# Four transformer layers on eight cores: first modulations on all partitions, FC1 reordered, keys by selecting, a split first stage

## Chip, cores and metric

One Trainium2 chip, all 8 cores, one launch. The time is the device time of the slowest core in microseconds (us). The cores don't talk to each other: each reads its inputs from DRAM and writes its own 256 rows of the output.

## What is computed

Four layers of the same form on x of shape (2, 1024, 288), with 16 heads of 18 channels and an MLP of 1152. `c` is a condition vector per batch; it gives six vectors of 288 a layer (shift, scale, gate, twice). Cut to what matters:

```python
mods = silu(c) @ ada_w + ada_b                       # six vectors of 288
sh1, sc1, g1, sh2, sc2, g2 = split(mods, 6)
h = layernorm(x) * (1 + sc1) + sh1                   # layer 2 has a norm weight and bias too
q, k, v = split_heads(h @ w_qkv + b_qkv)             # 16 heads of 18
x = x + g1 * (attention(q, k, v) @ w_proj + b_proj)
h = layernorm(x) * (1 + sc2) + sh2
x = x + g2 * (gelu(h @ w_fc1 + b_fc1) @ w_fc2 + b_fc2)
# layers 1, 2, 4: softmax over the tokens of the sequence, for each head
#   attn = softmax(einsum('bhqd,bhkd->bhqk', q, k) / sqrt(18))
# layer 3: softmax over the 16 heads, within each token
#   attn = softmax(einsum('nthd,ntkd->nthk', q, k) / sqrt(18))
```

## The kernel before

**Tiling.** Cores 0 to 3 hold the first batch, cores 4 to 7 the second. Each core computes all 1024 tokens of its batch (in an order of its own) through layers 1 to 3, and in layer 4 only its own 256 tokens as queries, against all 1024 keys. Text counts layers from 1, the code from 0: `l == CROSS` (2) is layer 3, the cross layer, `l == LAST` (3) is layer 4. Tokens lie on 128 partitions in eight tiles; the MLP runs in two halves of four tiles (`HALVES`), in the last layer in one of two tiles. Each large fp32 product is split in high and low parts and runs as several products (`product`, L1555). An fp32 product shows as two matmul records.

**Start.** SP issues the loads in a hand-written order: the condition, the first third of the condition weights (`load_ada(0)`, 648 KB), the two halves of x (576 KB each), then `spread_mods(0, 0)`: it waits until ScalarE has copied the modulations out of PSUM (`copy_mods`), stores them in DRAM and loads them back broadcast over all partitions; behind that stand the QKV weights. TensorE computes the modulations in `condition(0, 0)`: twelve products of 32 output rows and 144 columns, four side by side in the four row groups of bank 7. VectorE computes the statistics of all eight tiles, waits for the loaded modulations, then norms half 0, splits the QKV weights (ScalarE the high parts, L985, VectorE the low) and makes the low parts of half 0 (L1265 and L1269) before the first product.

**MLP.** `apply_norm` (L1238, L1245) writes the normed rows H, `transpose_h` turns them, ScalarE and VectorE make high and low parts, then FC1 runs nine chunks of 128 hidden channels a half (`FC`), in banks 6 and 7 by turns. ScalarE applies gelu (L1140) once chunk i is there and, from chunk 2 on, once `hid_lo` of chunk i - 2 is done; TensorE starts chunk i only after gelu i - 2. `low_hidden` (VectorE, L1464) computes `hid_lo`; it stands behind the norms of both halves. After the fifth chunk TensorE turns the second half's H (`SECOND`). The layer's residual rows of half 1 are added and normed meanwhile: scales (L1204 and following), then L1238 and L1245. FC2 (L1912 to L1914) needs `hid_lo` of all nine chunks. `keep_awake(bank, n)` (L1528) issues idle products ahead of the transposes. GpSimd finishes the next layer's modulations in `finish_mods` (L798 to L806) as soon as they are loaded: four operations for layer 2, one for the others.

**Cross layer.** Its QKV product comes out transposed in seven chunks of up to 126 rows (`C_HEADS` = 7 heads; values are rows 0 to 287, queries follow, then keys). ScalarE and VectorE copy each chunk to a `stage` tile; SP stores all seven (3456 KB) in DRAM; GpSimd loads them back (L866) as `c_v`, `c_q`, `c_k`, in which four groups of 32 partitions hold four quarters of the tokens: 18 channels and 8 mask rows each, keys last and in two parts. TensorE turns the values into token order (`turn_values`, four rounds in banks 6 and 7), then runs the score products for the maxima (L1661), which VectorE reduces.

**Last layer.** Four stages of four heads. A stage needs the row maxima of its scores first: `q_last` and `k_stack` pairs are loaded (SP, `load_pair`, L649), TensorE makes the products (L1764), VectorE reduces each unit of 1024 keys (L1398), negates and splits (L1401, L1408, L1410), and a DMA puts the negated maxima as extra rows in `q_last` (`load_neg`; L701 on SP, L1103 on ScalarE). Then turns follow, one for a key tile: score products (L1804), exponentials (L1121), products with the values (L1818, four heads side by side). `PASSES` and `aux_plan` set which maxima products run within which turn: a stage is a pass of eight turns of two units (two heads each), 32 turns in all; the next stage's maxima run inside the turns.

## Time and profile before

| | us |
| --- | --- |
| median of 3 runs | 1031.57 |
| lowest, highest | 1026.26, 1032.56 |
| profiled execution | 1029.29 |
| its span on the slowest core (core 3) | 1027.5 |
| spans of the eight cores | 1011.9 to 1027.5 |
| TensorE busy, slowest core | 902.1 (88%) |
| VectorE busy | 659.9 (64%) |
| ScalarE busy | 514.8 (50%) |
| GpSimd busy | 232.6 (23%) |

Busy shares are means over stages with different limits. What an edit is worth is read where it stands: which wait ends last there. PE is TensorE's matmuls, PEld its weight loads, DVE VectorE, ACT ScalarE, POOL GpSimd, SP the engine that issues most DMAs; SPq and ACTq are their issuing. The granted clock is TensorE's, 1 being 2.4 GHz and 0.5 being 1.2 GHz.

### The profile page before, as it was taken

How to read it: one execution, taken by the hardware profiler on the slowest of the kernel's cores; microseconds unless marked ns; L12 is line 12 of the kernel's file. 1: busy time of each engine (PE TensorE's matmuls, PEld its weight loads, DVE VectorE, ACT ScalarE, POOL GpSimd, SP SyncE). 2: the span in 40 equal slices, each digit the busy share in tenths (PEclk: the TensorE clock that was granted, in tenths of full speed). 3: DMA queues.
4: the chain of work that ended last, by engine and by line, in shares of the span. 5: the costliest groups of instructions: out<-in, count | busy, mean ns of one | idle time of the engine just before them, and what ended most of it. 6: DMA issues, size and time to landing. Idle time of an engine off the chain costs nothing.

```text
span 1027.5 us, 15243 instructions; the slowest of 8 cores (1011.9 to 1027.5 us)
## 1 busy us (share of the span) xinstructions
PE 902.1 (88%) x6078; PEld 502.9 (49%) x6078; DVE 659.9 (64%) x1084; ACT 514.8 (50%) x906; POOL 232.6 (23%) x240
## 2 busy tenths in 40 slices
PE   1889999999879998999999989995579889986967
PEld 1642222222658872212222278884568778862336
DVE  4568998992673776879998185651343565666723
ACT  1434678888342353468877934511124053343753
POOL 3124850000020032770000000002485000012680
PEclk9989999999989998999999999998559999986988
DMA  7375411000500056421100063009621400134410
GB/s 171 60 220 142 115 53 54 17 2 1 149 35 1 10 135 187 110 84 61 38 1 1 2 161 42 1 15 197 102 86 35 111 35 1 17 115 146 114 48 12
DMA packets 34354, 74.19 MB, mean 72 GB/s; under 512 B 6221, under 2 KB 10521, under 8 KB 34284
## 3 DMA queue, kind: packets, MB, share of 16 engines
q1 hardware_dynamic: 27708, 55.33, 20.1%
q0 software_dynamic: 6528, 17.88, 7.8%
q8 instruction: 48, 0.79, 0.3%
q14 instruction: 22, 0.18, 0.1%
q10 hardware_dynamic: 48, 0.01, 0.0%
HBM read 55.58 MB, written 16.31 MB: 70 GB/s over the span
## 4 chain that ended last, share of the span: by engine, by line
PE 64%; DVE 18%; DMA 8%; SPq 3%; issue 3%; ACT 3%; POOL 1%; ACTq 0%; DVEq 0%; POOLq 0%
PE ps L1555 15%; PE ps L1818 12%; PE ps L1804 12%; DVE maxima L1398 7%; PE ps L1764 7%; PE ps L1912 3%; PE ps L1914 3%; PE ps L1913 3%; DMA c_q<-heads_scratch 2%; PE ps L1541 2%; PE ps L1678 2%; DMA k_stack<-parts_scratch 1%; DMA q_stack<-neg_parts 1%; DVE hT_lo L1265 1%; DMA raw<-w_qkv 1%
## 5 line engine op out<-in xcount | busy, mean ns | idle before, releaser
L1398 DVE TENSOR_REDUCE maxima<-ps 128x2 f32<-128x1024 f32 x288 | 340.4, 1221 | 65.5 <-PE ps L1764 64.9
L1121 ACT ACTIVATE prob<-ps 128x512 f32<-128x512 f32 x576 | 313.6, 601 | 136.8 <-PE ps L1804 134.9
L1818 PE MATMUL ps<-prob,V 128*32 128x512 f32 (+1 forms) x1280 | 176.7, 569 | 1.6 <-ACT prob L1121 1.4
L1804 PE MATMUL ps<-q_stack,k_stack 118*128 118x512 bf16 x512 | 159.1, 388 | 8.5 <-DMA q_stack<-neg_parts 6.9
L1804 PEld LDWEIGHTS ps<-q_stack,k_stack 118*128 118x128 bf16 x512 | 36.4, 97 | 149.9 <-ACT prob L1121 118.6
L1764 PE MATMUL ps<-k_stack,q_stack 54*128 54x512 bf16 x608 | 96.3, 388 | 5.7 <-DVE H L1431 1.2
L1140 ACT ACTIVATE hid<-ps 128x512 f32<-128x512 f32 (+1 forms) x63 | 35.8, 568 | 88.3 <-PE ps L1555 76.3
L1912 PE MATMUL ps<-w_hi,hid_hi 128*128 128x288 f32 x234 | 71.3, 305 | 0.0
L1914 PE MATMUL ps<-w_lo,hid_hi 128*128 128x288 f32 x234 | 69.0, 295 | 0.0
L1913 PE MATMUL ps<-w_hi,hid_lo 128*128 128x288 f32 x234 | 69.0, 295 | 0.0
L1464 DVE TENSOR_TENSOR hid_lo<-hid,hid_hi 128x512 fp32r<-128x512 f32 (+1 forms) x63 | 40.8, 651 | 34.4 <-ACT hid_hi L1145 34.3
L1764 PEld LDWEIGHTS ps<-k_stack,q_stack 54*128 54x128 bf16 x608 | 24.0, 93 | 77.8 <-issue 30.1
L1555 PE MATMUL ps<-hT_hi,w_hi 128*128 128x512 f32 (+1 forms) x126 | 50.1, 398 | 13.3 <-ACT hid L1140 8.0
L1007 ACT CAST hT_hi<-ps 128x512 fp32r<-128x512 f32 (+1 forms) x40 | 21.1, 568 | 77.7 <-PE ps L1541 77.5
L1338 DVE TENSOR_TENSOR x<-x,ps 128x288 f32<-128x288 f32 x50 | 21.9, 452 | 58.6 <-PE ps L1915 50.9
L1818 PEld LDWEIGHTS ps<-prob,V 128*32 128x32 f32 x1280 | 27.5, 108 | 62.9 <-ACT prob L1121 43.2
L1541 PE MATMUL ps<-ident,H 128*128 128x128 f32 (+1 forms) x228 | 33.3, 305 | 26.0 <-DVE H L1245 26.0
L1555 PE MATMUL ps<-hT_lo,w_hi 128*128 128x512 f32 (+1 forms) x126 | 48.6, 386 | 0.0
L1555 PE MATMUL ps<-hT_hi,w_lo 128*128 128x512 f32 (+1 forms) x126 | 48.4, 384 | 0.0
L798 POOL TENSOR_SCALAR mods<-mods 128x576 f32<-128x576 f32 x2 | 3.4, 1706 | 196.2 <-DMA mods<-mods_scratch 196.2
L776 POOL TENSOR_TENSOR w_lo<-raw,w_hi 128x768 fp32r<-128x768 f32 (+1 forms) x24 | 46.0, 1916 | 2.0
L843 POOL DMA_DIRECT2D k_stack<-parts x6 | 3.5, 586 | 189.4 <-ACT parts L1068 189.4
(182 smaller groups left out, 1537.4 us busy)
## 6 DMA issues: line engine op xcount, KB each, us to landing
k_stack<-parts_scratch SPq DMA_DIRECT2D x42, 216.0 KB
q_stack<-parts_scratch SPq DMA_DIRECT2D x28, 216.0 KB
ada_tile<-ada_w SPq DMA_DIRECT2D x3, 1944.0 KB
raw<-w_fc POOLq DMA_DIRECT2D x12, 432.0 KB, 3.9
parts_scratch<-parts SPq DMA_DIRECT2D x16, 288.0 KB
raw<-w_fc POOLq DMA_DIRECT2D x12, 384.0 KB, 3.7
raw<-w_qkv SPq DMA_DIRECT2D x8, 432.0 KB, 12.5
heads_scratch<-stage SPq DMA_DIRECT2D x6, 504.0 KB
```

Source lines behind the costliest of these rows:

```text
L776: nc.gpsimd.tensor_tensor(lo, src, hi.bitcast(F32), ALU.subtract).then_inc(pool_chain, 1)
L1121: nc.scalar.activation(prob[:, turn % 2, k], ps[:, score_bank(l, u)], ACT.Exp, scale=ATTN_SCALE).then_inc(exp_done, 1)
L1398: nc.vector.reduce_max(dst, ps[:, bank:bank + 2], AX_X).then_inc(aux_free, 1)
L1464: nc.vector.tensor_tensor(hid_lo[:, i % FC, 0:width], hid[:, i % 2, 0:width], hid_hi[:, i % FC, 0:width].bitcast(F32), ALU.subtract).then_ ...
L1541: ins = nc.tensor.transpose(dst, src, ident[:])
L1555: ins = nc.tensor.matmul(dst, s, m, start=(n == 0), stop=(n == len(stationary) - 1))
L1764: ins = nc.tensor.matmul(ps[:, bank + j], q_of(l, r, h0 + j, slice(t * P, (t + 1) * P)), k_stack[r, h0 + j, half * HALF:(half + 1) * HALF] ...
L1804: ins = nc.tensor.matmul(ps[:, score_bank(l, u), j * width:(j + 1) * width], k_stack[0:SROWS, head, kc * P:(kc + 1) * P], q_of(l, slice(0, ...
L1818: ins = nc.tensor.matmul(ps[TILE_HEADS * j:TILE_HEADS * (j + 1), 7, 0:width], V[:, kc, head * VW:head * VW + TILE_HEADS], prob[:, turn % 2 ...
L1912: nc.tensor.matmul(bank, hid_hi[:, c, cols], w2_hi[:, c], start=(c == 0), stop=False)
L1913: nc.tensor.matmul(bank, hid_lo[:, c, cols], w2_hi[:, c], start=False, stop=False)
L1914: nc.tensor.matmul(bank, hid_hi[:, c, cols], w2_lo[:, c], start=False, stop=False)
```

## The change

1. **Layer 1's first modulations.** Shift and scale are computed by six products whose weights are the condition copied to 128 columns (`c_full`), so each lands on all partitions, in banks 7 and 6. ScalarE copies the shift, VectorE adds one to the scale. The store and the broadcast load go. Half 0 of x is loaded ahead of the condition weights, half 1 behind them; half 1's statistics move behind `low_parts` of half 0.
2. **FC1.** Banks are swapped (`fc1_bank`: 7 first). Chunk 0 waits for four residual rows of the layer, chunk 1 for all. `keep_awake(4, 6)` goes. `low_hidden(0)` and `(1)` stand between the second half's norms. `finish_mods` waits for the ninth FC1 chunk.
3. **Keys of the cross layer.** Only values and queries go by DRAM (five stores, 2304 KB). Each head's keys are selected from the staged chunks by an fp32 product with a shifted identity (`selector`): 64 products of 126 (or fewer) rows, 32 output rows and 256 columns, in eight units in the eight banks; VectorE adds the mask (`k_mask`) and writes `c_k`. The key loads and the key masks' loads go. The values turn in four rounds over two sets of four banks.
4. **The last layer's first stage** is split in two passes of two heads: 40 turns instead of 32, of which the first 16 have one unit, and four maxima units stand before the first turn instead of eight.

```diff
         return []
     if l == LAST:
-        return [(s, range(GH), 0, OWN) for s in range(STAGES[l])]
+        return [(0, (0, 1), 0, OWN), (0, (2, 3), 0, OWN)] + [(s, range(GH), 0, OWN) for s in range(1, STAGES[l])]
...
+def pass_heads(l, p):
+    stage, parts_, _, _ = PASSES[l][p]
+    if l == LAST:
+        return stage * STAGE_HEADS[l] + parts_[0], len(parts_)
+    return stage * STAGE_HEADS[l], STAGE_HEADS[l]
...
-C_LOADS = [(0, 0, NH), (1, 0, NH), (2, 0, 10), (2, 10, NH)]
+C_STORES = -(-2 * NH // C_HEADS)
+K_UNITS = NH // 2
+K_BANKS = (6, 7, 0, 1, 2, 3, 4, 5)
...
-def c_last(what, h1):
-    return (what * NH + h1 - 1) // C_HEADS
+def c_last(what):
+    return ((what + 1) * NH - 1) // C_HEADS
...
+def k_slot(head):
+    return divmod(2 * NH + head, C_HEADS)
...
-                n = 2 if p == 0 and kc < 4 else 1
+                n = 1
...
+def fc1_bank(i):
+    return 7 - i % 2
...
             sp.dma_start(cT[0:SADA], cond).then_inc(cond_loaded, 16)
             x_rows = x_in.rearrange("(p t) d -> p t d", t=TT)
+            sp.dma_start(x[:, 0:HT], x_rows[:, 0:HT]).then_inc(x_loaded[0], 16)
             load_ada(0)
-            for half in range(2):
-                sp.dma_start(x[:, half * HT:(half + 1) * HT], x_rows[:, half * HT:(half + 1) * HT]).then_inc(x_loaded[half], 16)
-            spread_mods(0, 0)
+            sp.dma_start(x[:, HT:TT], x_rows[:, HT:TT]).then_inc(x_loaded[1], 16)
             load_qkv_weights(0)
             load_ada(0, 1)
...
-                    for w, tile in enumerate((c_k, c_q)):
-                        sp.dma_start(tile[rows], masks_dram[w].unsqueeze(1).broadcast_to([MASKS, NH, QUARTER])).then_inc(c_masks_loaded, 16)
-                for e in range(C_CHUNKS):
+                    sp.dma_start(c_q[rows], masks_dram[1].unsqueeze(1).broadcast_to([MASKS, NH, QUARTER])).then_inc(c_masks_loaded, 16)
+                for e in range(C_STORES):
...
                     sp.wait_ge(c_half1_staged, e + 1)
                     r0 = C_HEADS * HD * e
-                    sp.dma_start(qkv_dram[r0:r0 + C_ROWS[e]], stage[e][0:C_ROWS[e]]).then_inc(c_stored[e], 16)
+                    rows = min(C_ROWS[e], 2 * NH * HD - r0)
+                    sp.dma_start(qkv_dram[r0:r0 + rows], stage[e][0:rows]).then_inc(c_stored[e], 16)
...
-                tiles_, n = (c_v, c_q, c_k), 0
                 source = qkv_dram.rearrange("(h d) n -> d h n", d=HD)
-                for what, h0, h1 in C_LOADS:
-                    while n <= c_last(what, h1):
-                        pool.wait_ge(c_stored[n], 16)
-                        n += 1
+                for what, tile in enumerate((c_v, c_q)):
+                    for e in range(0 if what == 0 else c_last(what - 1) + 1, c_last(what) + 1):
+                        pool.wait_ge(c_stored[e], 16)
                     for g in range(GROUP):
-                        pool.dma_start(tiles_[what][TILE_HEADS * g:TILE_HEADS * g + HD, h0:h1],
-                                       source[:, what * NH + h0:what * NH + h1, g * QUARTER:(g + 1) * QUARTER]).then_inc(c_loaded[what], 16)
-                pool.wait_ge(c_loaded[2], 32 * GROUP)
+                        pool.dma_start(tile[TILE_HEADS * g:TILE_HEADS * g + HD],
+                                       source[:, what * NH:(what + 1) * NH, g * QUARTER:(g + 1) * QUARTER]).then_inc(c_loaded[what], 16)
+                pool.wait_ge(c_loaded[1], 16 * GROUP)
+                pool.wait_ge(c_keys_ready, K_UNITS)
...
                 if l + 1 < L:
+                    pool.wait_ge(fc1_ready, before("fc", l) + FC)
                     finish_mods(l + 1)
...
-                act.wait_ge(ada_ready, mod_count(l, i))
+                act.wait_ge(ada_ready, mod_count(l, i) + 1)
                 nc.scalar.copy(ada_rows[:, c0 // 4:c1 // 4], ps[:, 7, c0 // 4:c1 // 4]).then_inc(mods_copied, 1)
-            copy_mods(0, 0)
+            act.wait_ge(ada_ready, 1)
+            nc.scalar.copy(mods[:, 0, 0], ps[:, 7, 0:D]).then_inc(shift_copied, 1)
...
-                    g0, b0 = 2 * (r // 2), r % 2 * GB // 2
+                    bank = 4 * (r % 2)
                     act.wait_ge(c_turned_ready, r + 1)
-                    dst = cross_v[:, g0 * GB * VW:(g0 + 2) * GB * VW].rearrange("p (g b c) -> p g b c", g=2, c=VW)[:, :, b0:b0 + GB // 2, 0:HD]
-                    nc.scalar.copy(dst, ps[:, 6:8, 0:GB // 2 * HD].rearrange("p g (b c) -> p g b c", c=HD)).then_inc(c_values_done, 1)
-                for e in range(C_CHUNKS):
+                    dst = cross_v[:, 0:BLOCKS * VW].rearrange("p (g b c) -> p g b c", g=GROUP, c=VW)[:, :, GB // ROUNDS * r:GB // ROUNDS * (r + 1), 0:HD]
+                    nc.scalar.copy(dst, ps[:, bank:bank + GROUP, 0:GB // ROUNDS * HD].rearrange("p g (b c) -> p g b c", c=HD)).then_inc(c_values_done, 1)
+                for e in range(C_STORES):
...
+            nc.vector.tensor_copy(c_full[0:SADA + 1], c_silu[0:SADA + 1].unsqueeze(2).broadcast_to([SADA + 1, 3, P])).then_inc(c_full_ready, 1)
             widen_condition()
...
+                nc.vector.memset(selector[:], 0.0).then_inc(dve_chain, 1)
+                nc.vector.reduce_max(k_mask[:], ident[:].rearrange("p (g r) -> p r g", g=GROUP)[:, HD:HD + MASKS], AX_X).then_inc(dve_chain, 1)
+                step()
+                dve.wait_ge(dve_chain, step())
+                nc.vector.tensor_copy(selector[:, :, 0:HD], ident[:, 0:C_HEADS * HD].rearrange("p (j d) -> p j d", d=HD)).then_inc(c_selector_ready, 1)
...
-                for e in (4, 5):
-                    dve.wait_ge(c_stored[e], 16)
+                for u in range(K_UNITS):
+                    dve.wait_ge(c_keys_ready, u + 1)
+                    nc.vector.tensor_tensor(c_k[:, 2 * u:2 * u + 2].rearrange("p h (i b) -> p h i b", i=MASKS),
+                                            ps[:, K_BANKS[u]].rearrange("p (h i b) -> p h i b", h=2, i=MASKS),
+                                            k_mask[:].unsqueeze(1).unsqueeze(3).broadcast_to([P, 2, MASKS, GB]), ALU.add).then_inc(c_keys_done, 1)
+                dve.wait_ge(c_stored[4], 16)
...
-            for half in range(2):
+            def first_scales(half):
                 dve.wait_ge(x_loaded[half], 16)
                 for t in range(half * HT, (half + 1) * HT):
                     last = row_stats(t)
-            scales(0, 0, TT, last)
-            dve.wait_ge(mods_first_loaded, 16)
-            nc.vector.tensor_scalar(mods[:, 0, 1], mods[:, 0, 1], 1.0, None, ALU.add).then_inc(mods_ready, 1)
+                scales(0, half * HT, (half + 1) * HT, last)
+            first_scales(0)
+            dve.wait_ge(ada_ready, 1)
+            nc.vector.tensor_scalar(mods[:, 0, 1], ps[:, 6, 0:D], 1.0, None, ALU.add).then_inc(mods_ready, 1)
+            dve.wait_ge(shift_copied, 1)
             dve.wait_ge(dve_chain, apply_norm(0, 0, 0, HT))
             repeat_last(slice(0, HT), HT)
             split_weights(0)
             low_parts(0, 0, 0, HALF)
+            first_scales(1)
             dve.wait_ge(dve_chain, apply_norm(0, 0, HT, TT))
             repeat_last(slice(HT, TT), HT)
...
                     scales(l, t0, t1, last, 1)
+                    if half == 1:
+                        low_hidden(0)
+                        apply_norm(l, 1, t0, t0 + 2, True)
+                        low_hidden(1)
+                        t0 += 2
                     dve.wait_ge(dve_chain, apply_norm(l, 1, t0, t1, True))
-                    repeat_last(slice(t0, t1), tiles)
+                    repeat_last(slice(half * tiles, t1), tiles)
...
-                    for i in range(FC):
+                    for i in range(2, FC):
...
-            condition(0, 0)
+            pe.wait_ge(c_full_ready, 1)
+            pe.wait_ge(ada_first_loaded, 32)
+            for n in range(2):
+                for k in range(3):
+                    rows = SADA + (k == 0)
+                    ins = nc.tensor.matmul(ps[:, 7 - n, 0:D], c_full[0:rows, k], ada_tile[0:rows, k, n * D:(n + 1) * D],
+                                           start=(k == 0), stop=(k == 2))
+            ins.then_inc(ada_ready, 1)
...
                         if r == 0:
-                            pe.wait_ge(c_half0_staged, 1)
-                            pe.wait_ge(c_half1_staged, 1)
+                            pe.wait_ge(c_keys_done, 6)
                             pe.wait_ge(c_loaded[0], 16 * GROUP)
+                        elif r == 1:
+                            pe.wait_ge(c_keys_done, K_UNITS)
                         else:
-                            pe.wait_ge(c_values_done, r)
-                        b0 = r % 2 * GB // 2
-                        for b in range(b0, b0 + GB // 2):
...
+                            pe.wait_ge(c_values_done, r - 1)
+                        for i in range(GB // ROUNDS):
+                            b = GB // ROUNDS * r + i
+                            for g in range(GROUP):
...
+                                ins = nc.tensor.transpose(ps[:, 4 * (r % 2) + g, i * HD:(i + 1) * HD], block_of(c_v, g, b, HD), ident[rows, rows])
                         ins.then_inc(c_turned_ready, 1)
+                    def turn_keys(u):
+                        last = k_slot(2 * u + 1)[0]
+                        if u == 0:
+                            pe.wait_ge(c_selector_ready, 1)
+                        pe.wait_ge(c_half0_staged, last + 1)
+                        pe.wait_ge(c_half1_staged, last + 1)
+                        for j in range(2):
+                            e, slot = k_slot(2 * u + j)
+                            for g in range(GROUP):
+                                ins = nc.tensor.matmul(ps[TILE_HEADS * g:TILE_HEADS * (g + 1), K_BANKS[u], j * QUARTER:(j + 1) * QUARTER],
+                                                       selector[0:C_ROWS[e], slot], stage[e][0:C_ROWS[e], g * QUARTER:(g + 1) * QUARTER], start=True, stop=True)
+                        ins.then_inc(c_keys_ready, 1)
...
                         for n in range(2):
                             part(e, n)
+                    for u in range(K_UNITS):
+                        turn_keys(u)
                     for r in range(ROUNDS):
                         turn_values(r)
-                    pe.wait_ge(c_masks_loaded, 32 * GROUP)
+                    pe.wait_ge(c_masks_loaded, 16 * GROUP)
                     pe.wait_ge(c_loaded[1], 16 * GROUP)
-                    pe.wait_ge(c_loaded[2], 32 * GROUP)
                     for r in range(TT):
                         if r == 0:
-                            pe.wait_ge(c_half0_staged, C_CHUNKS - 1)
-                            pe.wait_ge(c_half1_staged, C_CHUNKS - 1)
+                            pe.wait_ge(c_values_done, ROUNDS - 1)
                         elif r == 1:
-                            pe.wait_ge(c_half0_staged, C_CHUNKS)
-                            pe.wait_ge(c_half1_staged, C_CHUNKS)
...
+                            if l == LAST and p == 1 and i == 0:
                                 pe.wait_ge(stack_loaded[1], pair_loads(l))
...
                 if l + 1 < L:
                     condition(l + 1)
-                    keep_awake(4, 6)
                 mlp = 6 + 3 * HALVES[l] * (l != CROSS)
...
-                        pe.wait_ge(x1_done, before("tiles", l + 1))
+                        pe.wait_ge(x1_done, before("tiles", l) + min(4, TILES[l]))
                     for i in range(half * FC, (half + 1) * FC):
+                        if i == 1:
+                            pe.wait_ge(x1_done, before("tiles", l + 1))
                         if i >= 2:
                             pe.wait_ge(gelu_done, fc + i - 1)
-                        product(ps[:, 6 + i % 2, 0:width], weights(w1_hi, w1_lo, w1_x, slice(i % FC * P, (i % FC + 1) * P)),
+                        product(ps[:, fc1_bank(i), 0:width], weights(w1_hi, w1_lo, w1_x, slice(i % FC * P, (i % FC + 1) * P)),
```

## Rows read from the trace of the kernel before

**Rows 1.** The page, chain that ended last: shares of the span by engine.

```profile
PE 64%; DVE 18%; DMA 8%; SPq 3%; issue 3%; ACT 3%; POOL 1%; ACTq 0%; DVEq 0%; POOLq 0%
```

**Rows 2.** Timeline, core 3, start: start, us, engine, line, operation, count, idle before.

```profile
8.21 1.67 PE L1518 MATMUL ps<-ada_tile,c_wide 97*32 97x144 f32 x24 [8.21 <-DMA ada_tile<-ada_b]
...
18.49 0.31 DVE L1322 TENSOR_SCALAR mods<-mods 128x288 f32<-128x288 f32 x1 [3.09 <-DMA mods<-mods_scratch]
...
25.12 0.91 ACT L985 CAST wq_hi<-raw 128x864 fp32r<-128x864 f32 x1 [1.78 <-DMA raw<-w_qkv]
...
29.18 0.76 PE L1555 MATMUL ps<-hT_hi,wq_hi 128*128 128x512 f32 x1 [3.62 <-DVE hT_x L1269]
```

**Rows 3.** Timeline, core 3, layer 1's MLP.

```profile
273.69 0.38 DVE L1204 BATCH_NORM_AGGREGATE mv<-stats 128x2 f32<-128x6 f32 x4
...
277.09 1.80 DVE L1238 SCALAR_TENSOR_TENSOR H<-H,rstd,mods 128x288 f32<-128x288 f32 x4
...
279.28 1.60 PE L1528 MATMUL ps<-ident 128*128 128x128 f32 x12
...
285.69 0.38 DVE L1204 BATCH_NORM_AGGREGATE mv<-stats 128x2 f32<-128x6 f32 x4
...
286.03 1.66 POOL L800 TENSOR_SCALAR mods<-mods 128x576 f32<-128x576 f32 x1 [143.40 <-DMA mods<-mods_scratch]
...
293.37 1.81 DVE L1238 SCALAR_TENSOR_TENSOR H<-H,rstd,mods 128x288 f32<-128x288 f32 x4
...
296.85 0.80 PE L1555 MATMUL ps<-hT_hi,w_hi 128*128 128x512 f32 x1 [5.08 <-ACT hid L1140]
```

**Rows 4.** Timeline, core 3, cross layer, last QKV product and first scores.

```profile
704.84 0.40 PE L1555 MATMUL ps<-hT_x,wq_x 98*108 98x512 f32 x1
...
734.65 3.60 PEld L1661 LDWEIGHTS ps<-c_k,c_q 26*128 26x128 f32 x64 [8.35 <-issue]
```

**Rows 5.** Timeline, core 3, last layer's attention.

```profile
917.42 4.82 DVE L1398 TENSOR_REDUCE maxima<-ps 128x2 f32<-128x1024 f32 x4 [2.66 <-PE ps L1764]
...
928.58 0.17 DVE L1401 TENSOR_REDUCE neg_max<-maxima 128x8 f32<-128x16 f32 x1
...
934.04 0.61 PE L1804 MATMUL ps<-q_last,k_stack 118*128 118x256 bf16 x2 [2.64 <-DMA q_last<-neg_parts]
...
942.58 1.06 SPq L649 DMA_DIRECT2D k_stack<-parts_scratch  x2
...
988.42 0.64 PE L1818 MATMUL ps<-prob,V 128*32 128x256 f32 x8 [0.39 <-ACT prob L1121]
```

**Rows 6.** Spans and granted clocks by core.

```profile
core 6: 1016.0 us, clock 0.929
```

**Rows 7.** Chain, core 3: start, us, what; FC1's last four chunks, layers 1 and 2.

```profile
301.75 6.47 PE ps L1555 x28
...
625.04 6.45 PE ps L1555 x28
```

**Rows 8.** Windows, core 3: us, PE, PEld, DVE, ACT, POOL, clock, DMA share, GB/s.

```profile
691.00:735.00 44.00, 22.36 (x194) 18.65 (x196) 5.57 (x10) 7.80 (x13) 10.74 (x17) 0.72 0.88 162
```

**Rows 9.** Chain, core 3, turns of the last layer.

```profile
950.27 0.57 PE ps L1818 x8
...
951.81 0.57 PE ps L1818 x8
...
961.06 1.23 DVE maxima L1398
...
974.09 0.54 PE ps L1804 x4
```

**Rows 10.** Chain, core 6, the last layer's first turns.

```profile
935.42 5.71 DMA q_last<-neg_parts
...
942.93 1.01 PE ps L1818 x8
...
945.57 1.01 PE ps L1818 x8
```

61 lines of the change are left out of this document (30 added, 31 removed).

## The prediction

> **What bounds the kernel now.** I read the shares of the chain that ended last, then that chain in order of time, and for each place where something other than TensorE stands in it the timeline of every engine. TensorE carries 64% of the chain, VectorE 18%, DMA 8% [rows 1]. So time is won only where TensorE waits, or runs slow after a wait. Four such places are touched. (1) Nothing of the first product can start until 29.18 us [rows 2]. (2) In each MLP TensorE stops before the fifth FC1 chunk [rows 3]. (3) Between the cross layer's last product, which ends at 705.2, and the first score product at 734.65 lie 29.4 us [rows 4]. (4) The last layer's attention runs from 934.04 to 989.1 [rows 5]. Core 3 is the slowest; core 6, of 1016.0 us, is 11.5 us ahead [rows 6].
>
> **The start.** Before, shift and scale leave PSUM, go to DRAM and come back broadcast: twelve products end at 9.88, VectorE uses the result at 18.49, the first product runs at 29.18. After, six products with 128 output rows put them on all partitions, and the two DMAs go. These products are dearer. The twelve stood four abreast, so three in line: 1.67/3 = 0.56 us for 144 columns. The new ones stand six in line with 288 columns: 6.7 us at that rate, 3.3 were TensorE twice as fast; it just starts here, so the first is nearer, and I take 6.3. Their weights (648 KB) now come behind half of x (576 KB). Before, they were there at 8.21; I estimate 2.6 us more, 10.8. The modulations then stand at 17.1 and VectorE begins at 17.4 instead of 18.49. The QKV weights landed at 25.1, because the queue waited for the round trip before it issued them; now they are issued some 9 us earlier and no longer come last. From 17.4: two passes and a copy over H 3.9 (21.3), splitting the weights 3.2 (24.5), low parts 2.0 (26.5), first product 26.7. Gain **2.5 us**, bounds 0 (the x half costs its full time) and 6 (products at 3.3). The second half's statistics, 3.6 us, move behind the low parts; TensorE has three chunks of products there, over 7 us: they cost nothing, and the 3.6 if that cover were gone.
>
> **Around FC1.** In layer 1 TensorE waits 5.08 us for the gelu of chunk 2, which waits for hid_lo of chunk 0, which VectorE runs only after all norms of the second half [rows 3]. From its first aggregate to its last pass that norm chain takes 285.69 to 293.37 = 7.7 us; the first half's takes 273.69 to 277.09 = 3.4. Beside the long one stand GpSimd's four operations on the modulations, from 286.03. The change lets GpSimd wait for the ninth FC1 chunk, puts hid_lo of chunks 0 and 1 between the norms, drops six idle products ahead of the transposes (12 records, 1.60 us) and lets chunk 0 start after four residual rows. Worked forward: low parts end at 282.7 (1.3 sooner), chunks 0 to 3 run 282.8 to 289.4; VectorE starts its chain at 284.4, hid_lo 0 is there at 288.5, gelu 2 at 289.1; chunk 4 runs to 291.0; the last rows are ready at 291.3, their transposes end at 292.8, four chunks take 6.5: 299.2. Before, they ended at 301.75 + 6.47 = 308.2 [rows 7]. Gain 9.0. In layers 2 and 3 GpSimd has one operation there; the same working gives 628.9 against 631.5 and 839.5 against 843.3 (the third row of this kind, of which two stand there): 2.6 and 3.8. What follows is products back to back, so the gain stays: 15.4.
> The moved GpSimd work next meets hid_lo of the last chunks, and FC2 waits for those. I take 0.8 us, bounds 0 and 4.3 (7.7 - 3.4, what it cost before). Net **14.6 us**, bounds 10 and 17.
> The Trainium skill, "SBUF — State Buffer", section "Who interferes with whom", says that a VectorE instruction with two SBUF inputs and a GpSimd instruction that reads SBUF exclude each other for a whole instruction. hid_lo has two such inputs; by that page two of them could each wait for one operation of 1.66 us, 3.3 in place of 0.8, and the sum would come out 2.5 us higher. The stretched chain agrees with it.
>
> **Keys by selecting.** Two of seven stores, part of a third and a third of the loads go: 6912 KB stored and loaded become 4608, two thirds. In 691 to 735 the DMA engines were busy 0.88 x 44 = 38.7 us [rows 8], at a share of one for most of it. A third less is 12.9 us less: the last load is there near 721 instead of 734. TensorE gets 64 products of 32 output rows and 256 columns, four abreast. Same form: the last layer's weighting of values, 0.57 us for four [rows 9], 1.01 at half clock [rows 10]. 16 x 0.57 = 9.1: 705.3 to 714.4; VectorE's additions run behind them in other banks. The values' four rounds follow in two sets of banks, 4.5 to 7.8 us: 719 to 722. So I put the first score product at 721. Gain **13.7 us**, bounds 5 (products at half clock: 16.2 us) and 16. The reductions behind it are bound by VectorE as before. GpSimd waits for the last key product, earlier than for the loads: free.
>
> **The last layer's first stage.** Four maxima instead of eight stand before the first turn. Before, they ended at 928.75 and the first score came 5.3 us later [rows 5]. Now they end at 922.4, but ScalarE must still copy the last values and load a table before it issues its DMA, an estimated 2.5 us more: first score at 922.4 + 5.3 + 2.5 = 930.2, 3.8 us won. The price: 40 turns instead of 32. A turn is 4 score matmuls 0.54 + values 0.57 = 1.11 us, with a maximum's products 1.54; a turn of one unit is bound by VectorE's maximum, 1.23, say 1.25 [rows 9]. 16 x 1.25 + 12 x 1.54 + 12 x 1.11 = 51.8 against 20 x 1.54 + 12 x 1.11 = 44.1: 7.7 more. Against that, the old first turns waited for the next pair and ran at half clock, some 6 us. And a new wait: the second pass needs its negated maxima near 943.4, but SP issues them behind the pair loads, which end at 943.64 [rows 5]; at the 5.71 us of core 6 they land near 949. All of PE is queued behind. Core 6 shows what such a stall does: after it turns stood 2.64 us apart with 1.01 for the values [rows 10]. Turn by turn: second pass from 949.5, third from 963.5, fifth from 987.5, end 995 to 997 against 989.1. I charge **6 us**, bounds -4 (no stall) and +10.
>
> **Sum.** 2.5 + 13.7 + 14.6 - 6 = 24.8 us. The profiled execution took 1029.29 (span 1027.5, 1.8 around it): 1004.5. The median shown is 2.3 above it, so I name **1005**. Core 6 gains little at place (3), where its score products were earlier, but it starts 11.5 us ahead: no core should end later than core 3.
>
> **Rivals.** (a) The split stage pays: its negated maxima come in time, 3.8 us won instead of 6 lost: 995. For it: the waits on core 3 were short. Against: the order of SP's queue. (b) The keys' way stays long, by products at half clock or late queries: gain 5 to 7, 1012. For it: the clock fell there before. Against: it fell in an idle stretch that is now filled. (c) GpSimd's block costs its 4.3 us again behind FC1, somewhat more with layers 2 and 3: 1009. (d) Slower: after the new stall the clock stays at half through the last attention. 24 turns of two units at 2.64 instead of 1.54 or 1.11, 16 single ones at 2.0 instead of 1.25: 44 us, less 6 charged: 1043. It decides once 60% of the turns run so (26.5 of 44). Against: on core 6 a turn was back at 1.5 after some ten.
>
> **Chances.** Forecast (998 to 1009) 50%, (a) 22%, (b) 14%, (c) 12%, (d) 2%. Range 992 to 1016: it leaves out (d) and the far ends of (a) and (b). One per cent is about what a measurement tells from no change: faster by over 1% 0.94, within 0.04, slower 0.02.
>
> **What would show it.** First product at 26 to 28 us; layer 1's FC1 without the 5 us wait and GpSimd's four operations behind it; 15 to 17 us between the cross layer's last product and first score product; in the last layer a gap of some 5 us before the ninth turn, ended by the DMA of negated maxima, and an attention that ends 6 us later against its start of layer. No gap makes (a) right; over 20 us in the cross layer, (b).

## The result, and the profile after

| | before | changed |
| --- | --- | --- |
| median of 20 runs, us | 1035.87 | 1024.91 |
| ratio | | 0.9852 (95% interval 0.9811 to 0.9892) |
| span of core 3, profiled | 1027.5 | 1008.4 |
| mean span, cores granted 0.928 or more | 1017.5 (8 cores) | 1003.2 (cores 2 to 5) |

The change gains 1.5%, about 15 us; 26.6 were forecast, and 1024.91 us lies outside 992 to 1016 (0.9852 x 1031.57 would be 1016.3, just outside as well). The kernel before also took 4.3 us more in these 20 runs than the 1031.57 from which the forecast started. In part of the executions the cores of one die are granted a lower clock and the whole takes longer; the ratio leaves those out, and below only cores granted a clock of 0.928 or more are averaged.

The changed kernel, spans and clocks of some of its cores, with core 7, the slowest:

```profile
core 3: 1008.4 us, clock 0.941
core 4: 995.5 us, clock 0.947
core 5: 1010.0 us, clock 0.944
...
core 7: 1023.9 us, clock 0.913
```

The chain that ended last, by engine, on the page of the changed kernel's core 7 (granted 0.913; [rows 1] are core 3 at 0.935): TensorE's share rises from 64% to 71, VectorE's and the DMAs' fall.

```profile
PE 71%; DVE 15%; DMA 6%; issue 2%; ACT 2%; SPq 2%; POOL 1%; DVEq 0%; POOLq 0%
```

Where time went was read from TensorE's timeline of each core: the first and last products of a kind, and the stretches between them, averaged.

| stretch, us | before | changed | whole_stage | direct |
| --- | --- | --- | --- | --- |
| start to first product | 28.4 | 25.3 | 26.1 | 26.1 |
| last projection to FC2, layer 1 | 31.7 | 23.1 | 23.1 | 23.1 |
| the same, layer 2 | 25.5 | 22.9 | 23.0 | 22.9 |
| the same, layer 3 | 25.5 | 21.9 | 21.9 | 21.9 |
| FC2 to the next layer's first product | 48.7 | 48.7 | 48.6 | 48.6 |
| cross layer, last QKV to first score product | 28.5 | 18.9 | 18.4 | 10.7 |
| last layer, last QK product to first score product | 25.4 | 19.9 | 29.2 | 29.1 |
| first to last score product | 53.5 | 71.4 | 52.8 | 52.9 |
| last score product to end of projection | 10.6 | 9.0 | 10.5 | 10.9 |
| mean span | 1017.5 | 1003.2 | 994.0 | 987.5 |

A stretch that begins with a last product begins at its end. The last columns are experiments (below): `whole_stage` is the changed kernel without the split of the last layer's stage, `direct` is that kernel with other transfers in the cross layer. The rest of the span moves by under 1 us, but for layer 2's attention, which no edit touches: its mean lay between 205.4 and 209.2 us over all runs, and is 2.6 us longer in this profile.

Now the places of the prediction, all on core 3. The start, in the timeline:

```profile
11.10 5.68 PE L1572 MATMUL ps<-ada_tile,c_full 97*128 97x288 f32 x12 [11.10 <-DMA ada_tile<-ada_b]
...
26.52 0.77 PE L1606 MATMUL ps<-hT_hi,wq_hi 128*128 128x512 f32 x1 [2.33 <-DVE hT_x L1298]
```

The products begin 2.9 us later than before, since the weights stand behind half of x, and take 5.7 us; still the first product runs at 26.5 instead of 29.2 [rows 2].

Layer 1's MLP, VectorE's and GpSimd's rows in the timeline:

```profile
280.61 0.38 DVE L1233 BATCH_NORM_AGGREGATE mv<-stats 128x2 f32<-128x6 f32 x4
...
284.01 0.69 DVE L1492 TENSOR_TENSOR hid_lo<-hid,hid_hi 128x512 fp32r<-128x512 f32 x1
284.62 0.94 DVE L1267 SCALAR_TENSOR_TENSOR H<-H,rstd,mods 128x288 f32<-128x288 f32 x2
...
286.08 0.94 DVE L1267 SCALAR_TENSOR_TENSOR H<-H,rstd,mods 128x288 f32<-128x288 f32 x2
...
295.66 1.72 POOL L827 TENSOR_SCALAR mods<-mods 128x576 f32<-128x576 f32 x1 [148.63 <-PE ps L1606]
```

The aggregates start 280.61 and the last pass starts 286.08, with a hid_lo before each pair; GpSimd's block begins behind the ninth chunk. No wait of 5 us for gelu is left [rows 3].

The cross layer, TensorE's timeline:

```profile
691.39 0.40 PE L1606 MATMUL ps<-hT_x,wq_x 98*108 98x512 f32 x1
691.72 7.12 PE L1692 MATMUL ps<-stage,selector 126*32 126x256 f32 x128
704.40 1.96 PE L1679 MATMUL ps<-ident,c_v 18*128 18x18 f32 x63 [5.56 <-DMA c_v<-heads_scratch]
708.42 1.98 PE L1679 MATMUL ps<-ident,c_v 18*128 18x18 f32 x65 [2.06 <-issue]
711.10 1.25 PE L1724 MATMUL ps<-c_k,c_q 26*128 26x128 f32 x16 [0.69 <-ACT cross_v L1050]
```

The 64 key products take 7.1 us, then TensorE waits 5.6 us for the **values**: their load, issued from 686.4 on, is there at 704.3. What ends the stretch is the **queries'** load. On cores 0, 2, 4, 5 and 6 the profile puts the wait before the first score product down to it, and GpSimd, which waits for the same load, goes on 0.19 us behind that product (core 4: TensorE, GpSimd); the same 0.19 us stand on core 3, whose GpSimd row is the last.

```profile
702.14 4.16 PE L1724 MATMUL ps<-c_k,c_q 26*128 26x128 f32 x64 [1.04 <-DMA c_q<-heads_scratch]
702.33 1.46 POOL L923 DMA_DIRECT2D raw<-w_proj_c  x2 [18.13 <-DMA c_q<-heads_scratch]
```

```profile
711.29 1.46 POOL L923 DMA_DIRECT2D raw<-w_proj_c  x2 [18.86 <-DMA c_q<-heads_scratch]
```

From the last QKV product to the first score product it is 19.3 us on this core; 15.8 were forecast, against 29.4 before [rows 4].

The last layer, TensorE's timeline, then SP's:

```profile
898.40 0.59 PE L1867 MATMUL ps<-q_last,k_stack 118*128 118x256 bf16 x2 [2.93 <-DMA q_last<-neg_parts]
...
900.54 1.07 PE L1881 MATMUL ps<-prob,V 128*32 128x256 f32 x4
...
902.62 1.07 PE L1881 MATMUL ps<-prob,V 128*32 128x256 f32 x4
...
908.00 1.04 PE L1827 MATMUL ps<-k_stack,q_last 54*128 54x512 bf16 x4 [2.77 <-DMA k_stack<-parts_scratch]
...
909.97 0.37 PE L1832 MATMUL ps<-ident,neg_max 128*4 128x128 f32 x1
...
922.26 0.58 PE L1867 MATMUL ps<-q_last,k_stack 118*128 118x256 bf16 x2 [6.83 <-DMA q_last<-neg_parts]
```

```profile
905.73 0.62 SPq L700 DMA_DIRECT2D parts_scratch<-parts  x1
911.18 0.77 SPq L676 DMA_DIRECT2D q_last<-parts_scratch  x2
...
914.22 0.94 SPq L676 DMA_DIRECT2D k_stack<-parts_scratch  x2
915.20 1.38 SPq L728 DMA_DIRECT2D q_last<-neg_parts  x2
```

The second pass waits 6.8 us for its negated maxima, which SP issues at 915.20, behind the fifth chunk's store, the wait for its landing and eight pair loads. From the second pass's score at 922.26 back to the attention's start at 898.40 are 23.9 us. And TensorE ran at half clock meanwhile: values' products of 1.07 us, granted clock 0.64 from 898 to 934 (columns as in [rows 8]):

```profile
898.00:934.00 36.00, 25.64 (x115) 5.89 (x116) 17.73 (x20) 8.38 (x14) 11.71 (x14) 0.64 0.49 140
```

### The profile page after: what moved, and what is told of

It reads as the page before. It is cut to its first block, busy times and chain, and to the rows that moved or that the text cites. A ratio compares the mean times of both kernels' runs of the same rounds, so it can differ in the third digit from the quotient of the medians.

```text
span 1023.9 us, 15441 instructions; the slowest of 8 cores (995.5 to 1023.9 us)
## 1 busy us (share of the span) xinstructions
PE 929.3 (91%) x6163; PEld 513.2 (50%) x6163; DVE 661.8 (65%) x1108; ACT 514.7 (50%) x906; POOL 227.3 (22%) x232
## 3 DMA queue, kind: packets, MB, share of 16 engines
q1 hardware_dynamic: 26712, 53.33, 19.1%
## 4 chain that ended last, share of the span: by engine, by line
PE 71%; DVE 15%; DMA 6%; issue 2%; ACT 2%; SPq 2%; POOL 1%; DVEq 0%; POOLq 0%
PE ps L1606 18%; PE ps L1881 13%; PE ps L1867 12%; PE ps L1827 8%; DVE maxima L1440 6%; PE ps L1974 4%; PE ps L1976 3%; PE ps L1975 3%; PE ps L1592 2%; PE ps L1741 2%; DMA c_q<-heads_scratch 2%; DMA q_stack<-neg_parts 1%; DVE hT_lo L1294 1%; DVE cross_neg L1327 1%; DMA parts_scratch<-parts 1%
## 5 line engine op out<-in xcount | busy, mean ns | idle before, releaser
L1881 PE MATMUL ps<-prob,V 128*32 128x512 f32 (+1 forms) x1280 | 187.3, 577 | 1.6 <-ACT prob L1149 1.4
L1827 PE MATMUL ps<-k_stack,q_stack 54*128 54x512 bf16 x608 | 98.4, 396 | 4.5 <-DVE H L1473 1.8
L1827 PEld LDWEIGHTS ps<-k_stack,q_stack 54*128 54x128 bf16 x608 | 24.8, 94 | 76.8 <-issue 32.7
L1974 PEld LDWEIGHTS ps<-w_hi,hid_hi 128*128 128x128 f32 x234 | 46.0, 197 | 2.9 <-issue 1.0
```

The source lines that it names most:

```text
L1827: ins = nc.tensor.matmul(ps[:, bank + j], q_of(l, r, h0 + j, slice(t * P, (t + 1) * P)), k_stack[r, h0 + j, half * HALF:(half + 1) * HALF] ...
L1881: ins = nc.tensor.matmul(ps[TILE_HEADS * j:TILE_HEADS * (j + 1), 7, 0:width], V[:, kc, head * VW:head * VW + TILE_HEADS], prob[:, turn % 2 ...
L1974: nc.tensor.matmul(bank, hid_hi[:, c, cols], w2_hi[:, c], start=(c == 0), stop=False)
```

## The experiments

Ratios are to the kernel before on the same chip. "Last layer" is the sum of its three stretches in the table: 89.5 us before, 100.3 changed. "Attention" is the stretch from the first to the last score product. `pool_early`, `low_late` and `order_only` were executed once: they have stretches and no ratio. The changed kernel itself, profiled twice, had an attention of 71.4 and of 70.1 us (`after_again`, cores 4 to 7) and a last layer of 100.3 and 98.4, so differences of 1 to 2 us there tell nothing.

**The split, taken away and alone.** `whole_stage` is the changed kernel with these lines as before; `split_alone` is the kernel before with the split. `after_again` is the changed kernel once more.

```diff
-        return [(0, (0, 1), 0, OWN), (0, (2, 3), 0, OWN)] + [(s, range(GH), 0, OWN) for s in range(1, STAGES[l])]
+        return [(s, range(GH), 0, OWN) for s in range(STAGES[l])]
...
-                n = 1
+                n = 2 if p == 0 and kc < 4 else 1
```

> The changed kernel again, so that the others of this set have it on the same chip. Both theories: ratio to the kernel before 0.980 to 0.989; in the last layer some 71 us from the first to the last score product.

> The changed kernel with the last layer's first stage whole again (one pass of four heads, eight maxima before the first turn). Theory: the split costs about 11 us net; its attention goes back from 71.4 to about 53.5 us, its start comes 5 us later, and the whole is 10 to 12 us faster than the changed kernel (ratio to before 0.974). Rival: the last layer is bound by its parts' stores and loads, so the time only moves from the turns to ahead of them: attention 66, within 3 us of the changed kernel.

> The kernel before with the split of the last layer's first stage alone. Theory: 9 to 12 us slower than before (ratio 1.009 to 1.012). Rival, that only its meeting with the other parts makes it cost so much: within 4 us of before.

| | ratio (95% interval) | last layer, us |
| --- | --- | --- |
| after_again | 0.9838 (0.9773 to 0.9904) | 98.4 |
| whole_stage | 0.9746 (0.9674 to 0.9818) | 92.5 |
| split_alone | 1.0115 (1.0067 to 1.0163) | 97.7 |

The split alone makes the kernel before 1.2% slower. Without it the changed kernel's ratio is 0.9% lower, some 9.5 us where 10 to 12 were expected; the two intervals overlap, but the mean spans are apart (994.0 us against 1003.2, and 1004.6 in `after_again`). It is the largest part of the missing gain: 8.2 us of last layer on the kernel before (97.7 - 89.5), 7.8 on the changed one (100.3 - 92.5; 5.9 by `after_again`). The other 3.0 us of the last layer's 10.8 are there with the stage whole too: it starts 3.8 us later in the new kernel than in the old one (29.2 against 25.4 us). On core 3 its pair loads are issued 1.1 to 1.3 us later behind the last QK product than before; why was not tried.

**SP's order.** `neg_early` issues the second pass's negated maxima ahead of the last pair loads.

```diff
                     store_low(4)
+                    load_neg(1)
                     wait_stored([4])
                     load_pair(4)
```

> The changed kernel with one edit: SP issues the second pass's negated maxima ahead of the wait for the fifth chunk's stores and of the pair loads 4 and 5. Theory: the split costs most by this queue; the stall before the ninth turn, 6.8 us ended by that DMA, shrinks to 3 us or less, and the whole is 4 to 5 us faster than the changed kernel. Rival: the half clock and the eight added turns carry the cost; under 1.5 us faster.

Ratio 0.9818 (0.9724 to 0.9911), last layer 97.1, attention 68.3: by ratio 2 us of the forecast 4 to 5, with intervals wide enough for either or for nothing. The mechanism shows in the trace: the second pass starts 15.2 us behind the first in the mean, where the changed kernel took 24.3. Its TensorE timeline (core 3) shows the stall gone from the second pass and there again ahead of the third:

```profile
899.82 0.61 PE L1829 MATMUL ps<-k_stack,q_last 54*128 54x512 bf16 x4 [1.84 <-DMA k_stack<-parts_scratch]
...
923.77 0.58 PE L1869 MATMUL ps<-q_last,k_stack 118*128 118x256 bf16 x2 [7.15 <-DMA q_last<-neg_parts]
```

**The clock.** `awake` (on `whole_stage`, the first edit) and `split_awake` (on the changed kernel, the second) put idle products in TensorE's waits.

```diff
-                    keep_awake(2, 5)
+                    keep_awake(2, 14 if l == LAST else 5)
```

The same with 9 in place of 14, and ahead of the wait for a pass's negated maxima:

```diff
+                            if l == LAST and p in (1, 2):
+                                keep_awake(score_bank(l, u), 12 if p == 1 else 5)
```

> The changed kernel with the last layer's stage whole and 14 idle products instead of 5 ahead of the last layer's first turn. Theory: TensorE's clock is at half there after its idle time (first values' products 1.0 us instead of 0.57); with the gap filled the first turns run at full clock and the last layer's attention, 52.8 us from first to last score product, is 3 to 5 us shorter. Rival: the clock fell already before the idle products, in the wait for the pair loads, and the turns stay as they are, within 1 us.

> The changed kernel with idle products where TensorE waits in the last layer: 9 instead of 5 ahead of the first turn, 12 ahead of the second pass's first score product, 5 ahead of the third's. Theory: the split costs most because its single-unit turns run at half clock (2.08 us apart where 1.25 was forecast), so with the clock kept up the last layer's attention, 71.4 us from first to last score product, falls by 6 to 10 us. Rival: as in the whole stage, what bounds the turns then is VectorE's maxima and the loads; under 2 us.

`awake`: the clock came back (windows of core 3, `whole_stage` then `awake`), but the attention stayed, at 53.2 us against 52.8; last layer 90.6, ratio 0.9749 (0.9705 to 0.9793) against 0.9746.

```profile
904.00:912.00 8.00, 7.48 (x36) 1.80 (x40) 5.76 (x6) 3.06 (x6) 1.34 (x2) 0.50 0.48 131
```

```profile
904.00:912.00 8.00, 5.68 (x44) 1.79 (x44) 7.22 (x7) 3.82 (x7) 1.34 (x2) 1.00 0.49 151
```

`split_awake`: 70.1 us of attention, as in `after_again`; ratio 0.9890 (0.9716 to 1.0065). Its turns ran 1.2 us apart where the clock was full, but the wait for the third pair grew from 2.8 to 6.0 us (core 3), and the 2.9 us of idle products before the second pass only filled part of its wait:

```profile
905.88 0.63 PE L1883 MATMUL ps<-prob,V 128*32 128x256 f32 x4
...
907.08 0.63 PE L1883 MATMUL ps<-prob,V 128*32 128x256 f32 x4
...
914.08 1.04 PE L1827 MATMUL ps<-k_stack,q_last 54*128 54x512 bf16 x4 [6.04 <-DMA k_stack<-parts_scratch]
...
927.74 0.39 PE L1869 MATMUL ps<-q_last,k_stack 118*128 118x256 bf16 x2 [3.75 <-DMA q_last<-neg_parts]
```

My theory fell in both: half clock is there, but here it fills time in which TensorE would otherwise wait, for transfers and, in the whole stage, VectorE's maxima.

**The order on TensorE.** In the changed kernel the transpose of the second pass's negated maxima (909.97) stands behind a maxima product that waits for the third pair. `order_only` moves two such products from turns 5 and 6 to 9 and 10; `order_early` has `neg_early`'s edit as well.

```diff
-                n = 1
+                n = 0 if p == 0 and kc in (4, 5) else 2 if p == 1 and kc in (0, 1) else 1
```

> The changed kernel with no maxima products in turns 5 and 6 of the last layer and two in each of turns 9 and 10, so that the transpose of the second pass's negated maxima no longer stands behind a product that waits for the third pair's load. Theory: TensorE's order makes the negated maxima late, but SP's order (the store wait and eight pair loads ahead of them) holds them anyway: the attention, 71.4 us, falls by 0 to 2 us alone. Rival: TensorE's order is what counts; 5 us or more alone.

> As order_only, with the negated maxima issued by SP ahead of the fifth chunk's pair loads as well. Theory: both orders together held the second pass; with both mended they are issued some 5 us earlier than with SP's alone (68.3 us), and the attention is 60 to 65 us. Rival: the third pass's negated maxima, behind the pair loads 6 and 7, take the stall over as in neg_early; 67 to 69.

Attention 70.5 and 68.2 us; `order_early`'s ratio is 0.9818 (0.9781 to 0.9856). Alone the edit gives 1 us or nothing, as the theory said. On core 3 of `order_only` the transpose runs at 906.79, with no wait for a load ahead of it, yet SP issues the maxima only at 915.97, and the second pass starts 23.6 us behind the first, as in the changed kernel (23.9):

```profile
906.79 0.27 PE L1832 MATMUL ps<-ident,neg_max 128*4 128x128 f32 x1
...
922.42 0.58 PE L1867 MATMUL ps<-q_last,k_stack 118*128 118x256 bf16 x2 [12.18 <-DMA q_last<-neg_parts]
```

```profile
915.97 1.38 SPq L728 DMA_DIRECT2D q_last<-neg_parts  x2
```

So SP's queue alone held the second pass. With SP's order mended as well it starts after 13.2 us in the mean (15.2 in `neg_early`), and the rival was right: the third pass takes the stall over. On core 3 of `order_early` VectorE has the third pass's negated maxima ready at 923.54 and SP issues them at 923.57, so neither queue holds them; behind the eight transfers of pair loads 6 and 7, issued just before, they are used at 935.30 only (VectorE, SP, TensorE).

```profile
923.26 0.28 DVE L1454 TENSOR_TENSOR neg_parts<-ps,neg_parts 8x128 bf16<-8x128 f32 x1
```

```profile
923.57 1.32 SPq L728 DMA_DIRECT2D q_last<-neg_parts  x2
```

```profile
935.30 0.59 PE L1869 MATMUL ps<-q_last,k_stack 118*128 118x256 bf16 x2 [8.85 <-DMA q_last<-neg_parts]
```

**The cross layer's transfers.** `direct` is `whole_stage` with values and queries moved from the staged chunks straight to `c_v` and `c_q`, and with the weights' columns and the selectors ordered to suit.

```diff
-                    sp.dma_start(qkv_dram[r0:r0 + rows], stage[e][0:rows]).then_inc(c_stored[e], 16)
+                    for what, h, row, m in c_pieces(e):
+                        for g in range(GROUP if what < 2 else 0):
+                            dst = (c_v, c_q)[what][TILE_HEADS * g:TILE_HEADS * g + HD, h:h + m]
+                            sp.dma_start(dst, stage[e][row:row + HD * m, g * QUARTER:(g + 1) * QUARTER]).then_inc(c_stored[e], 16)
```

> The changed kernel with the last layer's stage whole, and the cross layer's values and queries moved straight from the staged chunks into c_v and c_q (24 transfers of SBUF to SBUF, 1 KB pieces) in place of 5 stores to DRAM and 8 loads; the weights' columns are ordered to suit, and the selectors follow. Theory: after the key products TensorE waits for the values' load, so the time from the last QKV product to the first score product, 18.4 us, falls to 12 to 14 (7.1 key products, 4 values turned) and the whole by 5 us. Rival: the 1 KB pieces, not the way over DRAM, fill the DMA engines: the stretch stays within 2 us of 18.4.

> The kernel of the run named direct once more, as the measure for the others of this set. Both theories: ratio to before 0.969 to 0.975.

> The kernel of the run named direct once more, as the measure for direct_order. Both theories: ratio to before 0.969 to 0.975.

| | ratio (95% interval) |
| --- | --- |
| direct | 0.9715 (0.9646 to 0.9784) |
| direct_again | 0.9731 (0.9564 to 0.9898) |
| direct_third | 0.9682 (0.9655 to 0.9709) |

Against the 0.969 to 0.975 expected `direct_third` lies just below. The stretch is 10.7 us in all three, below the theory's 12 to 14, and TensorE doesn't wait in it (core 0 of `direct`, timeline, then the window of its transfers; below it the window of `whole_stage`'s core 0 while its loads ran):

```profile
690.21 7.12 PE L1706 MATMUL ps<-stage,selector 126*32 126x256 f32 x128
697.25 3.76 PE L1693 MATMUL ps<-ident,c_v 18*128 18x18 f32 x128
700.98 4.15 PE L1739 MATMUL ps<-c_k,c_q 26*128 26x128 f32 x64
```

```profile
676.50:697.00 20.50, 20.50 (x188) 14.64 (x186) 8.93 (x15) 3.52 (x6) 0.00 (x0) 1.00 0.44 112
```

```profile
681.00:700.00 19.00, 11.64 (x265) 8.41 (x268) 7.14 (x10) 3.48 (x6) 1.19 (x3) 0.77 0.87 105
```

The way over DRAM, of the values first and then of the queries, was what the changed kernel waited for. Pieces of 1 KB in SBUF to SBUF transfers take the DMA engines to a share of 0.44 at 112 GB/s, where the loads from DRAM stood at 0.87 for 105 GB/s. They also start as each chunk is staged and need no second trip; which of the two gave more was not tried.

**FC1.** `pool_early` and `low_late`, both on `whole_stage`, undo GpSimd's wait and the order of hid_lo.

```diff
-                    pool.wait_ge(fc1_ready, before("fc", l) + FC)
```

```diff
-                    if half == 1:
-                        low_hidden(0)
-                        apply_norm(l, 1, t0, t0 + 2, True)
-                        low_hidden(1)
-                        t0 += 2
```

> The changed kernel with the last layer's stage whole, and GpSimd's last step of the modulations unhooked from the ninth FC1 chunk, as before the change. Theory of the prediction: its operations stretch VectorE's norms, so layer 1's stretch from the last projection to FC2, 23.1 us, grows by 2 to 4.3, layers 2 and 3 (one operation) by 0 to 1. Rival: the order of hid_lo does it all; no stretch grows by over 0.5.

> The changed kernel with the last layer's stage whole, and hid_lo of chunks 0 and 1 behind all norms of the second half again. Theory of the prediction: gelu 2 waits for hid_lo 0, so TensorE waits before the fifth FC1 chunk in each layer; the stretches from projection to FC2 grow by 1 to 3 us each. Rival: with GpSimd out of the way the norms are short enough, under 0.5 us each.

| last projection to FC2, us | layer 1 | layer 2 | layer 3 |
| --- | --- | --- | --- |
| whole_stage | 23.1 | 23.0 | 21.9 |
| pool_early | 28.4 | 23.4 | 22.4 |
| low_late | 25.3 | 25.2 | 25.5 |

Both count, as the prediction had it; layer 3's 3.6 us for the order of hid_lo lie above the 1 to 3 expected. The swapped banks, the idle products left out and chunk 0's shorter wait were not tried singly. GpSimd's four operations cost layer 1 5.3 us, more than the 2 to 4.3 expected, and the rows of `pool_early` (core 3) show how: VectorE's operation on four elements a partition lasts 1.26 us beside them instead of 0.16, two norm passes 2.10 instead of 0.94.

```profile
286.22 1.41 POOL L831 TENSOR_TENSOR mods<-mods,ln_row 128x576 f32<-128x576 f32 x1
286.40 1.26 DVE L1254 SCALAR_TENSOR_TENSOR rstd<-newton,rstd 128x4 f32<-128x4 f32 x1
...
287.71 1.93 POOL L833 TENSOR_TENSOR mods<-mods,ln_row 128x576 f32<-128x576 f32 x1
288.30 2.10 DVE L1266 SCALAR_TENSOR_TENSOR H<-H,rstd,mods 128x288 f32<-128x288 f32 x2
```

The Trainium skill, "SBUF — State Buffer", section "Who interferes with whom", calls the port pair that VectorE and GpSimd share an exclusive lock. This case agrees: the small operation ends with the GpSimd operation of 1.41 us that runs beside it, at 287.66 and 287.63.

**All together.** `direct_awake` adds `awake`'s idle products to `direct`; `direct_split` adds the split, `neg_early` and the idle products; `direct_order` the split, `order_early`'s two edits, and pair loads 6 and 7 behind the third pass's negated maxima:

```diff
-                    if l == LAST and p == 1:
+                    if l == LAST and p == 2:
                         load_pair(6)
                         load_pair(7)
```

> The kernel of the run named direct, with 14 idle products instead of 5 ahead of the last layer's first turn. From the run named awake, whose clock came back while the turns stayed bound by maxima and loads: within 2 us of the run direct_again. Rival: the higher clock gives 3 us or more.

> The kernel of the run named direct, with the last layer's first stage split again, the second pass's negated maxima issued early and the idle products of the run split_awake. Theory: with queue and clock mended the split still has eight turns more, and ends within 3 us of the whole stage, on either side. Rival: the split then pays by its earlier start; 4 us or more faster than the whole stage.

> The kernel of the run named direct with the last layer's first stage split, both orders mended as in order_early, and pair loads 6 and 7 issued behind the third pass's negated maxima instead of the second's. Theory: the last layer from its QKV products to its projection falls from 92.9 us (whole stage) to 84 to 89, since the split now keeps its earlier start. Rival: the eight added turns and one-by-one maxima keep it at 92 or more.

| | ratio (95% interval) | last QK to first score | attention | last layer |
| --- | --- | --- | --- | --- |
| direct_third | 0.9682 (0.9655 to 0.9709) | 27.8 | 55.5 | 93.4 |
| direct_awake | 0.9721 (0.9616 to 0.9826) | 26.8 | 53.8 | 91.1 |
| direct_split | 0.9786 (0.9691 to 0.9881) | 20.1 | 65.6 | 95.3 |
| direct_order | 0.9664 (0.9638 to 0.9689) | 19.5 | 61.3 | 91.0 |

`direct_awake` stayed within 2 us of `direct_again`, as expected (0.9721 against 0.9731). `direct_split`'s last layer is 2.4 us longer than `direct`'s 92.9, inside the 3 us expected; its ratio is 0.0055 above `direct_again`'s, which would be more, but the intervals overlap. With two pair loads behind the third pass's maxima the attention is 61.3 us, where `order_early` had 68.2. Between these two runs the cross layer's transfers differ as well, and that part was not run alone; but on core 3 the third pass's maxima now come 6.6 us after their issue instead of 11.7, and the second pass's first score product waits 0.3 us (`direct_order`, TensorE and SP):

```profile
902.86 0.38 PE L1884 MATMUL ps<-q_last,k_stack 118*128 118x256 bf16 x2 [0.31 <-DMA q_last<-neg_parts]
...
919.40 0.58 PE L1884 MATMUL ps<-q_last,k_stack 118*128 118x256 bf16 x2 [3.74 <-DMA q_last<-neg_parts]
```

```profile
912.78 1.32 SPq L744 DMA_DIRECT2D q_last<-neg_parts  x2
```

The last layer's 91.0 us lie above the 84 to 89 of my theory and below the rival's 92. The split no longer costs: 2.4 us less than `direct_third` there (the three profiles of `direct` lie within 0.5), level with `direct_awake`, and a ratio that its interval does not tell from `direct_third`'s. That it pays is not shown. Both beat the kernel before by 3.2 to 3.4%, where the changed kernel gained 1.5%.

## Why the prediction was wrong

By its own steps, on core 3, where it was made:

| step | forecast, us | measured on core 3, us |
| --- | --- | --- |
| start | -2.5 | -2.7 |
| FC1, layers 1, 2, 3 | -9.0, -2.6, -3.8 | -8.6, -2.6, -3.7 |
| given back before FC2's end | +0.8 | 0.0 |
| keys by selecting | -13.7 | -10.1 |
| last layer, attention and what leads to it | +6 | +10.3 |
| sum | -24.8 | -17.4 (the span: -19.1) |

The step that failed is the last layer's: the time at which the second pass's negated maxima arrive. Two more fell short, the keys' last load and the base from which the sum was subtracted.

**Start and FC1** were right, in mechanism and size, the start without an experiment of its own. `pool_early` and `low_late` show both halves of the FC1 mechanism. The 0.8 us for GpSimd's work beside the last chunks did not come, nor did the 3.3 that the prediction set beside it from the Trainium skill, "SBUF — State Buffer", section "Who interferes with whom": there the trace differs, and the hid_lo that ran beside GpSimd took 0.69 us, as it does alone.

**Keys** was right in mechanism and 3.6 us off. The forecast let the last load be there near 721, 15.8 us behind the last QKV product, because a third of the bytes went, and had 9.1 us of key products and up to 7.8 us of turning end at the same time. The products were cheaper (7.1 us), but the turning waited for the values' load, 17.9 us from its first issue to its landing, and the queries' load was there only 19.3 us behind the last QKV product. On this core the two end together, on most others the queries alone set the end. That is the part of rival (b) about late queries; `direct`, which removes that way, brings the stretch to 10.7 us.

**The split** is the term that failed most: charged 6, it cost 10.3 on this core and 10.8 in the mean against the kernel before. Some 8 of these are the split's own (`split_alone`, `whole_stage`), so 2 us of the miss are its own price; 3.0 more are what the whole stage loses in the new kernel too, and their cause stays open. The mechanism named, SP's queue ahead of the second pass's negated maxima, was there: a wait of 6.8 us before the ninth turn. Mis-sized was when they come: forecast 19.3 us after the attention's start (949.5 - 930.2), measured 23.9. I had left SP's pair loads where they stood in the kernel before, ending at 943.64 [rows 5], 35.0 us after the last QK product's end; here they end at 915.16, 36.8 after it. From there to the second pass I allowed 5.9 us, and it took 7.1. And the attention itself started 1.5 us sooner behind that product than forecast, which the queue did not follow. `neg_early` shows the queue to be the cause of this stall (15.2 us instead of 24.3), `order_only` that the transpose's place on TensorE is not. What I did not see at all is that mending the second pass passes the stall to the third, whose negated maxima are issued right behind pair loads 6 and 7. I also had single turns at 1.25 us where they took 2.08 at half clock, yet `split_awake` shows that this costs about 1 us at most, since the transfers decide. On the other side the start gained 5.5 us in the mean, where 3.8 were forecast.

**The base** failed too. I subtracted the terms from the slowest core's time and wrote that no core should end later than core 3. Core 3 was 10.0 us above the mean of 1017.5 before and gained 19.1; the mean gained 14.3, and core 5, granted 0.944, ended at 1010.0, behind core 3. I also named 1005 where the sum and the 2.3 us up to the median give 1006.8. 2.6 us of the difference in the mean are layer 2's attention, which varies between runs.

Of the rivals, (a) and (c) were wrong. (b) was half right: the queries were late, the products were not at half clock, and the gain lay between. (d) did not happen: the turns came back to full clock by the third pass.

## What to carry to other kernels

Before pricing "behind the loads on SP", ask when that queue gets there in the new kernel, not in the old: it has its own waits (here a store's landing), and they do not move with the work that starts earlier. Where two in-order queues stand ahead of a value, mend each alone; here the transpose ran 3 us earlier and won nothing. When a transfer's bytes shrink, ask which transfer then lands last; where a tile only changes partitions, try moving it within SBUF. A stage split for an earlier start needs every later pass's inputs issued ahead of loads that nobody waits for yet; here it stopped costing only after that. And subtract from the mean core, adding the spread back, not from the slowest.

## What was not expected of the hardware

- The same 1 KB pieces: as loads from DRAM they stood at a DMA share of 0.87 at 105 GB/s, and the values' landed 17.9 us after the first was issued (core 3, changed kernel); from SBUF to SBUF the share was 0.44 at 112 GB/s and TensorE never waited for them.
- A VectorE operation of 0.16 us took 1.26 us beside a GpSimd operation of 1.41 us. hid_lo, 0.69 us alone, took 1.84 where it started 0.12 us into a GpSimd operation with two inputs (core 2 of `pool_early`, below), and stayed at 0.69 where it started 1.15 us into the one with one input (all cores of the changed kernel). Whether the inputs or the moment decides was not tried.

```profile
289.06 1.43 POOL L829 TENSOR_TENSOR ln_row<-mods,ln_row 128x576 f32<-128x576 f32 x1
289.18 1.84 DVE L1491 TENSOR_TENSOR hid_lo<-hid,hid_hi 128x512 fp32r<-128x512 f32 x1
```

- With 5.8 us of idle products in a wait the window behind it was granted 1.00, where it was 0.50 with 2.3 us of them, and the attention got no shorter.
- Behind the 63rd transposing product of the values TensorE stood for 0.3 to 5.8 us on seven of the eight cores, put down to "issue", while the loads ran; in `direct` this pause is gone. Its cause was not tested.
